# Output projection in six single-pass matmuls with a split Wo, and a new order on GpSimd

### Which function is being tuned?

```python
imp = (gelu(x @ W1 + b1) @ W2 + b2)[..., 0]
idx = sort(top_k(imp, 64))
k, v = split(x[idx] @ Wkv);  k = rope(k, idx);  q = rope(x @ Wq, positions)
scores = where(idx > position, -1e9, q @ k.T * HD ** -0.5)
attn = softmax(scores) * sigmoid(imp[idx])
x = layernorm(x + (attn @ v) @ Wo)
hdn = silu(x @ gate_w.T * gate_s) * (x @ up_w.T * up_s)
out = layernorm(x + hdn @ down_w.T * down_s)
```

### Which lines change?

The projection's operands are split into high and low halves, Wo by VectorE after the first selection's picks, oT with the high half copied by ScalarE and the low half subtracted by VectorE. VectorE's new instruction stands first in the step that projects the tile. `project` is six matmuls in place of four instructions, and waits for the low half; so do the transposes that reuse the bank. The halves lie in slots of `hid_hi` that are not yet in use. The values take both factors in one GpSimd instruction, without the product `gatem`. On GpSimd, the values of sequence 1 and norm 1 move ahead of the low halves of the down weights. In the second layernorm tile 6 moves from VectorE and ScalarE to GpSimd.

```diff
 def values(engine, ops, b):
-    engine.wait_ge(s_gatem, b + 1)
+    engine.wait_ge(s_gate, b + 1)
 ...
-        ops.tensor_scalar(vblk[:, b, :, j, 0:HD], v4, gatem[:, b, j:j + 1], None, ALU.mult).then_inc(s_vblk, 1)
+        ops.tensor_scalar(vblk[:, b, :, j, 0:HD], v4, gate_sel[:, b:b + 1], halfm[:, j:j + 1], ALU.mult, ALU.mult).then_inc(s_vblk, 1)
 # GpSimd
+    if g == 1:
+        values(pool, nc.gpsimd, 1)
+    norm1(g)
     if g <= DW_PIECES:
         low(dw_lo, dw, dw_hi, g - 1, DW_PIECES, s_dw_hi, s_dw_lo)
-    norm1(g)
-    if g == 1:
-        values(pool, nc.gpsimd, 1)
 ...
     shift2(G - 3)
+    pool.wait_ge(s_mv2, G - 1)
+    pool.tensor_scalar(ve2[:, :], mv2[:, G - 2, 1:2], EPS, 1.0, ALU.add, ALU.mult).then_inc(s_ve2, 1)
+    pool.wait_ge(s_ve2, 1)
+    pool.tensor_tensor(rs2[:, G - 2:G - 1], ve2[:, :], neghalf[:, :], ALU.pow).then_inc(s_rs2_pool, 1)
+    pool.wait_ge(s_rs2_pool, 1)
+    pool.tensor_scalar(x2[:, G - 2, :], y2[:, G - 2, :], mv2[:, G - 2, 0:1], rs2[:, G - 2:G - 1],
+                       ALU.subtract, ALU.mult).then_inc(s_x2_pool, 1)
 # ScalarE
-    act.activation(oT[:, g % 2, :, :], oT_bank[:, 0:D].rearrange("p (c t) -> p c t", c=DC),
+    act.activation(oT_hi[:, g % 2, :, :], oT_bank[:, 0:D].rearrange("p (c t) -> p c t", c=DC),
                    ACT.Copy).then_inc(s_oT, 1)
 # VectorE
-    dve.wait_ge(s_gate, b + 1)
-    v.tensor_scalar(gatem[:, b, :], halfm, gate_sel[:, b:b + 1], None, ALU.mult).then_inc(s_gatem, 1)
 ...
     pick(NT - 1)
+    dve.wait_ge(l_wo, 16)
+    v.tensor_copy(wo_hi[:, :, :], wo[:, :, :]).then_inc(s_wo_hi, 1)
+    dve.wait_ge(s_wo_hi, 1)
+    v.tensor_tensor(wo_lo[:, :, :], wo[:, :, :], wo_hi[:, :, :].bitcast(F32), ALU.subtract).then_inc(s_wo_lo, 1)
     keys(0)
 ...
+    def oT_rest(g):
+        dve.wait_ge(s_oT, g + 1)
+        if g >= 2:
+            dve.wait_ge(s_wo, g - 1)
+        v.tensor_tensor(oT_lo[:, g % 2, :, :], oT_bank[:, 0:D].rearrange("p (c t) -> p c t", c=DC),
+                        oT_hi[:, g % 2, :, :].bitcast(F32), ALU.subtract).then_inc(s_oTlo, 1)
     for step in range(STEPS):
+        g = tile_at(step, WO_LAG)
+        if g is not None:
+            oT_rest(g)
         if step == NORM_LAG:
 ...
     stats2(G - 1)
-    invert2(G - 2)
     aggregate2(G - 1)
-    last_norm(G - 2)
     invert2(G - 1)
     last_norm(G - 1)
 # TensorE
     if oT_before(g):
-        pe.wait_ge(s_oT, oT_before(g))
+        pe.wait_ge(s_oTlo, oT_before(g))
 ...
 def project(g):
-    pe.wait_ge(s_oT, g + 1)
+    pe.wait_ge(s_oTlo, g + 1)
 ...
-    for c in range(DC):
-        last = mm(wo_bank[:, 0:D], oT[:, g % 2, c, :], wo[:, c, :], start=c == 0, stop=c == DC - 1)
+    terms = [(o_part, w, c) for c in range(DC) for o_part, w in ((oT_hi, wo_hi), (oT_lo, wo_hi), (oT_hi, wo_lo))]
+    for n, (o_part, w, c) in enumerate(terms):
+        last = mm(wo_bank[:, 0:D], o_part[:, g % 2, c, :], w[:, c, :], start=n == 0, stop=n == len(terms) - 1)
     last.then_inc(s_wo, 1)
```

More of the change, by code:

```diff
@@ L137, in layer_kernel @@
         sel = sb("sel", [P, NB, SELW])
-        gatem = sb("gatem", [P, NB, 2])
         ks = sb("ks", [P, NB, KVH, HD])
@@ L157, in layer_kernel @@
         o = sb("o", [P, 2, D])
-        oT = sb("oT", [P, 2, DC, P])
+        oT_hi = sb("oT_hi", [P, 2, DC, P], F32R)
+        wo_hi, wo_lo = (hid_hi[:, SLOTS - n, :].rearrange("p (c d) -> p c d", c=DC) for n in (1, 2))
+        oT_lo = hid_hi[:, SLOTS - 3, :].rearrange("p (s c t) -> p s c t", s=2, c=DC)
         Y1_BUFS = 3
@@ L179, in layer_kernel @@
         rs2 = sb("rs2", [P, G])
+        ve2 = sb("ve2", [P, 1])
         nm2 = sb("nm2", [P, G])
@@ L188, in layer_kernel @@
         names = """warm xhi xlo xhi1 xlo1 wqkv_hi wqkv_lo gu_hi gu_lo dw_hi dw_lo lo_sum flagp flag order row identb ones eps half mb2 h hT impb imp ownp impc iotap rank S2 eg eg1 gate
-            qkv qraw qc qs qr qTp qT selp sel kc ks krep kT kblk gatem vblk maskT
-            scores nmax sh pr prTp prT pv rden o oTp oT wo y1 st1 mv1 ve1 rs1 nm1 x1 x1Tp x1T x1lo
-            gup sil hidf hhi hlo hlo_dve down z2 y2 y2_pool st2 mv2 sd2 rs2 nm2 x2 x2_last stored""".split()
+            qkv qraw qc qs qr qTp qT selp sel kc ks krep kT kblk vblk maskT
+            scores nmax sh pr prTp prT pv rden o oTp oT oTlo wo_hi wo_lo wo y1 st1 mv1 ve1 rs1 nm1 x1 x1Tp x1T x1lo
+            gup sil hidf hhi hlo hlo_dve down z2 y2 y2_pool st2 mv2 sd2 rs2 rs2_pool ve2 nm2 x2 x2_pool x2_last stored""".split()
         s = {n: sem("s_" + n) for n in names}
@@ L194, in layer_kernel @@
          s_gate, s_qkv, s_qraw, s_qc, s_qs, s_qr, s_qTp, s_qT, s_selp, s_sel, s_kc, s_ks, s_krep, s_kT,
-         s_kblk, s_gatem, s_vblk, s_maskT, s_scores, s_nmax, s_sh, s_pr, s_prTp, s_prT, s_pv, s_rden, s_o,
-         s_oTp, s_oT, s_wo, s_y1, s_st1, s_mv1, s_ve1, s_rs1, s_nm1, s_x1, s_x1Tp, s_x1T, s_x1lo, s_gup, s_sil,
-         s_hidf, s_hhi, s_hlo, s_hlo_dve, s_down, s_z2, s_y2, s_y2_pool, s_st2, s_mv2, s_sd2, s_rs2, s_nm2, s_x2, s_x2_last, s_stored) = (s[n] for n in names)
+         s_kblk, s_vblk, s_maskT, s_scores, s_nmax, s_sh, s_pr, s_prTp, s_prT, s_pv, s_rden, s_o,
+         s_oTp, s_oT, s_oTlo, s_wo_hi, s_wo_lo, s_wo, s_y1, s_st1, s_mv1, s_ve1, s_rs1, s_nm1, s_x1, s_x1Tp, s_x1T, s_x1lo, s_gup, s_sil,
+         s_hidf, s_hhi, s_hlo, s_hlo_dve, s_down, s_z2, s_y2, s_y2_pool, s_st2, s_mv2, s_sd2, s_rs2, s_rs2_pool, s_ve2, s_nm2, s_x2, s_x2_pool, s_x2_last, s_stored) = (s[n] for n in names)
         h_bank = [bank[0], bank[1]]
@@ L339, in _ @@
                     sp.wait_ge(s_x2, g + 1)
+                elif g == G - 2:
+                    sp.wait_ge(s_x2_pool, 1)
                 else:
-                    sp.wait_ge(s_x2_last, g - (G - 2) + 1)
+                    sp.wait_ge(s_x2_last, 1)
                 sp.dma_start(out_d[tok(g), :], x2[:, g, :]).then_inc(s_stored, 16)
@@ L616, in _ @@
                     norm2(g - 1)
+                    continue
                 act.wait_ge(s_mv2, g + 1)
@@ L798, in invert2 @@
             def invert2(g):
-                dve.wait_ge(s_sd2, g + 1)
+                dve.wait_ge(s_sd2, min(g + 1, G - 1))
                 v.reciprocal(rs2[:, g:g + 1], sd2[:, g:g + 1]).then_inc(s_rs2, 1)
@@ L831, in last_norm @@
             def last_norm(g):
-                dve.wait_ge(s_rs2, g + 1)
+                dve.wait_ge(s_rs2, G - 1)
                 v.tensor_scalar(x2[:, g, :], y2[:, g, :], mv2[:, g, 0:1], rs2[:, g:g + 1],
@@ L1001, in o_T @@
                 if g >= 1:
-                    pe.wait_ge(s_oT, g)
+                    pe.wait_ge(s_oTlo, g)
                 pe.wait_ge(s_qT, qT_before(g))
@@ L1015, in project @@
             def project(g):
-                pe.wait_ge(s_oT, g + 1)
+                pe.wait_ge(s_oTlo, g + 1)
                 if g == 0:
-                    pe.wait_ge(l_wo, 16)
+                    pe.wait_ge(s_wo_lo, 1)
                 pe.wait_ge(s_qT, min(G, (2 * g + WO_LAG - QT_AT) // 2 + 1))
-                for c in range(DC):
-                    last = mm(wo_bank[:, 0:D], oT[:, g % 2, c, :], wo[:, c, :], start=c == 0, stop=c == DC - 1)
+                terms = [(o_part, w, c) for c in range(DC) for o_part, w in ((oT_hi, wo_hi), (oT_lo, wo_hi), (oT_hi, wo_lo))]
+                for n, (o_part, w, c) in enumerate(terms):
+                    last = mm(wo_bank[:, 0:D], o_part[:, g % 2, c, :], w[:, c, :], start=n == 0, stop=n == len(terms) - 1)
                 last.then_inc(s_wo, 1)
```

### What did one profiled run look like?

How to read it: one execution, slowest core, us unless ns; L and a number is a source line. 1 busy time by engine, 2 the same in 40 slices (tenths; PEclk the granted TensorE clock), 3 DMA queues, 4 the chain that set the end, 5 groups by cost and what they waited for, 6 DMA issues and landing times.

```text
span 108.9 us, 2103 instructions
## 1 busy us (share of the span) xinstructions
PE 98.8 (91%) x657; PEld 78.9 (73%) x657; DVE 76.3 (70%) x185; ACT 67.2 (62%) x145; POOL 70.8 (65%) x111
## 2 busy tenths in 40 slices
PE   5949999999999999797999999999989999999910
PEld 2325998676887778584787889978868787899900
DVE  1059947768999999998477886175744684588882
ACT  5015557489949758494495556837475537786870
POOL 7200899999799999998935050506985444599830
PEclk9999999999999999999999999999999999999997
DMA  2999996000000000000000000000000000000334
GB/s 73 247 315 385 403 371 259 0 6 0 0 3 0 12 0 0 0 0 0 0 6 0 0 0 6 0 0 0 0 0 6 3 0 0 0 9 0 119 122 145
DMA packets 3899, 6.78 MB, mean 62 GB/s; under 512 B 1328, under 2 KB 2736, under 8 KB 3632
## 3 DMA queue, kind: packets, MB, share of 16 engines
q1 hardware_dynamic: 3744, 6.43, 17.2%
q10 hardware_dynamic: 144, 0.20, 0.7%
HBM read 5.59 MB, written 1.05 MB: 61 GB/s over the span
## 4 chain that ended last, share of the span: by engine, by line
PE 64%; DVE 9%; POOL 6%; issue 6%; ACT 6%; DMA 5%; POOLq 0%; DVEq 0%; ACTq 0%
PE bank L995 10%; PE bank L902 7%; PE bank L979 6%; PE twins L1041 6%; PE twins L1052 5%; DMA xT_mem<-xT_dram 5%; PE bank L1052 5%; PE bank L913 4%; PE twins L968 4%; PE bank L1041 4%; PE bank L1021 3%; PE twins L965 2%; PE bank L942 2%; PE twins L876 2%; DVE nmax L759 1%
## 5 line engine op out<-in xcount | busy, mean ns | idle before, releaser
L995 PE MATMUL bank<-vblk,prT 128*128 128x34 f32 x128 | 15.9, 269 | 1.3 <-ACT prT L566 0.8
L995 PEld LDWEIGHTS bank<-vblk,prT 128*128 128x128 f32 x128 | 15.6, 192 | 1.9 <-ACT prT L566 1.0
L290 DVE SCALAR_TENSOR_TENSOR sh<-twins,early,pr 128x512 f32<-128x512 f32 (+1 forms) x12 | 9.0, 750 | 11.2 <-ACT pr L500 11.0
L500 ACT ACTIVATE pr<-twins,early 128x512 f32<-128x512 f32 (+1 forms) x12 | 8.2, 685 | 9.5 <-PE twins L1052 9.5
L759 DVE TENSOR_REDUCE nmax<-twins 128x8 f32<-128x512 f32 x16 | 10.9, 683 | 3.7 <-PE twins L968 3.7
L406 POOL TENSOR_TENSOR hid_lo<-sh,hid_hi 128x512 fp32r<-128x512 f32 x7 | 9.0, 1291 | 6.1 <-ACT hid_hi L506 6.0
L1041 PE MATMUL twins<-xT_hi,gu_hi 128*128 128x512 f32 x44 | 12.7, 406 | 0.0
L566 ACT ACTIVATE prT<-bank 128x512 f32<-128x512 f32 x16 | 9.6, 598 | 4.3 <-PE bank L979 4.2
L1052 PE MATMUL twins<-xT_lo,gu_hi 128*128 128x512 f32 x44 | 12.0, 391 | 0.0
L590 ACT ACTIVATE pr<-sh 128x512 f32<-128x512 f32 x16 | 10.1, 631 | 3.0 <-DVE sh L763 2.8
L763 DVE TENSOR_TENSOR sh<-twins,nmax 128x512 f32<-128x512 f32 x16 | 11.1, 692 | 0.5
(11 more groups left out here) (132 smaller groups left out, 248.9 us busy)
## 6 DMA issues: line engine op xcount, KB each, us to landing
ffn_mem<-gu_dram SPq DMA_DIRECT2D x1, 1408.0 KB, 8.2
xT_mem<-xT_dram SPq DMA_DIRECT2D x2, 512.0 KB, 6.3
xT_mem<-x_dram SPq DMA_DIRECT2D x1, 1024.0 KB, 5.3
out_dram<-ffn_mem SPq DMA_DIRECT2D x8, 128.0 KB, 1.7
ffn_mem<-dw_dram SPq DMA_DIRECT2D x1, 768.0 KB, 9.6
wqkv<-wqkv_dram SPq DMA_DIRECT2D x1, 384.0 KB, 6.1
wo<-wo_dram SPq DMA_DIRECT2D x1, 256.0 KB, 6.8
early<-early_dram ACTq DMA_DIRECT2D x1, 199.0 KB, 2.6
```

Source lines behind the costliest of these rows:

```text
L290: nc.vector.scalar_tensor_tensor(out=hidf[0:rows, n % 3, :], in0=up, scalar=us[0:rows, i:i + 1], in1=sil[0:rows, n % 2, :], op0=ALU.mult, ...
L995: last = mm(pv_bank[:, at:at + 2 * (HD + 1)], prT[:, k % 3, j, :], vblk[:, g // NT, kv, :, :], start=True, stop=True)
```

### How long did it take before?

| | |
|---|---|
| median of three runs | 110.23 us (110.11 to 110.27) |
| profiled execution, its own time | 110.63 us |
| its span in the profile | 108.9 us |
| TensorE matmul, busy | 98.8 us (91%) |
| VectorE, busy | 76.3 us (70%) |
| ScalarE, busy | 67.2 us (62%) |
| GpSimd, busy | 70.8 us (65%) |
| chain that ended last | TensorE 64%, VectorE 9%, GpSimd 6%, ScalarE 6%, DMA 5% |

### Did it help?

The edit cost 7.5% of the run time.

| | before | after |
|---|---|---|
| median | 110.25 us (110.11 to 110.27) | 118.4 us (118.18 to 119.25) |
| ratio to before | 1 | 1.0754 (1.0723 to 1.0785) |
| profiled execution, its own time | 110.63 us | 121.06 us |
| its span | 108.9 us | 119.3 us |
| mean granted TensorE clock | 0.994 | 0.951 |

The change made the kernel 7.5% slower, by 8.3 us.

A forecast was written before the change was run, and what follows sets the result against it. It took TensorE as otherwise full around tile 6 and VectorE as the full engine in steps 6 and 8. Its sum, 1.9 - 0.4 + 0.8 + 0.5 - 1.0 - 0.4 - 0.1 = 1.3 us more, gave 111.5 us, between 110.3 and 112.6.

The forecast's parts named there:

- Tile 6's subtraction behind the first hidden unit, a hole of 2.1 us: Tile 6's projection begins only near 72.55 us; the hole costs 1.9 us net of the cheaper matmuls.
- The 0.4 us set against it: Part of tile 6's 1.9 us returns, because TensorE now idles shortly before the second batch's units.
- it stands behind all VectorE work of the step before: oT's low half, about 0.4 us, opens a step on VectorE; applied to tile 6 and the first hidden unit.
- Steps 6 and 8, 0.8 us for VectorE's work: In steps 6 and 8 VectorE is the full engine, so two subtractions add about 0.8 us.
- steps 10 and 12, 0.5 us for the query transposes: Step 10's transposes wait for the subtraction too; steps 10 and 12 add 0.5 us net of cheaper projections.
- The earlier values, 1.0 us: The weighing at 51.88 us starts as GpSimd's values end; having them earlier returns up to 0.97 us.
- the last norms, 0.1 us: The last norms, at the kernel's end, give back 0.1 us.
- The cheaper matmuls, 0.22 us a tile: Projection: six single-pass matmuls take 0.72 us against four instructions' 0.94 us; at most 1.8 us over eight tiles.
- 0.4 us in steps 14 and 16: The projections in steps 14 and 16 return 0.4 us.

### Why was the prediction wrong?

The forecast was slower, by 1.3 us, to 111.5 us; measured were 8.3 us, 118.4 us. The direction and one of the places were right, the size was far off, and several terms of the sum failed.

The main cause is the wait of TensorE for the new low half of oT (the transposed attention result), which VectorE subtracts in program order behind older work. With the old projection and all else of the change the kernel took 110.38 us; with the six matmuls but no subtraction 110.04 us; with a subtraction in the same place for which nobody waits 111.43 us; with the waits 118.4 us. So 7.1 of the 8.3 us hang on waiting, the half clock behind the waits included, at most 1.3 us on VectorE's work, and the matmuls themselves are a small gain. Most of the waiting hangs on two places: moving the subtractions of tiles 6 and 7 ahead of a hidden unit (VectorE's product in the feed-forward part, which waits for ScalarE's Silu), one place each in VectorE's order, took the kernel from 118.4 to 113.18 us.

Term by term, where a step is a stage of the pipeline, two to a tile:

- *Tile 6's subtraction behind the first hidden unit, a hole of 2.1 us.* Right: 2.06 us. The 0.4 us set against it is about right too: a wait of 0.33 us for GpSimd's layernorm, at 80.7 us before, is gone.
- *Tile 7.* This is a term that the sum left out. Its subtraction stands behind a hidden unit in the same way, and TensorE idled another 1.89 us. The rule "it stands behind all VectorE work of the step before" was written down and then applied to one of the two tiles for which that work is a hidden unit.
- *Steps 6 and 8, 0.8 us for VectorE's work, and steps 10 and 12, 0.5 us for the query transposes.* Mis-sized, by the wait that was counted for the later pair only. The transposes, which reuse the PSUM bank of oT, waited in all four: 1.13 and 1.37 us in steps 6 and 8, 0.52 and 0.48 us in steps 10 and 12, 3.5 us together. A transpose for the next tile stands early in its step, and waits for ScalarE's copy, VectorE's older work and the subtraction one after another. What these waits are worth in the end is only bounded: with the two late tiles mended the kernel still took 2.8 us more than with the old projection, and a variant whose transposes waited for ScalarE alone still took 112.98 us; it won 2.3 us by tile 3 and had 0.8 us of that left at tile 7. Where all of that remainder goes is not settled.
- *TensorE's clock.* Not in the sum at all. Behind holes the granted clock fell from 1.00 to 0.50, from 2.4 to 1.2 GHz, in two stretches of the profiled execution. With useless matmuls in the holes it stayed full and the kernel took 116.85 us: about 1.5 us at least are the clock's. The Trainium skill (TensorE: Matmul & The Clock Gate, Part 1) says that the clock is gated at half or at full rate by how busy the engine has been; the stretch at 0.50 agrees. The fall is not the same in every kernel: with tiles 6 and 7 mended the waits of steps 6 to 12 stayed at 3.5 us, and the clock of that profile stayed full behind them.
- *The earlier values, 1.0 us, and the last norms, 0.1 us.* The first was read rightly in its cause: the weighing in step 11 lost its wait, although the profile had named a ScalarE copy as its releaser. Its size was read from the weight load, which stood idle for 0.97 us; the matmuls stood idle for 0.76 us. But the kernel with only these parts of the change took 110.38 us, 0.3 us more than before: by the two traces 0.8 us was won up to the last matmul and 1.0 us lost behind it, where GpSimd's operation on tile 6 took 1.23 us and ended after VectorE's. The norms were a cost, not a gain of 0.1 us. A second cost was put at nothing: the low halves of the down weights, now later on GpSimd, held ScalarE for 1.50 us and TensorE behind it for 0.47 us.
- *The cheaper matmuls, 0.22 us a tile, and 0.4 us in steps 14 and 16.* Over-sized. In the chain of waits six matmuls took 0.79 us against 0.94 us, 0.15 us a tile; over all eight tiles the kernel without the subtraction took 110.04 us, 0.3 us less than with the old projection. And step 16 gave nothing back: its projection waited 0.59 us for its own subtraction.

That slower came out is no luck, since the hole behind the hidden unit was forecast and came; the size failed because the same wait was not followed for the other tiles, and because what the clock does behind a hole was left out.

### What carries over to other kernels?

An instruction put in front of a matmul costs not only its duration but the time until its engine, in program order, reaches it: find the instruction ahead of it in the new order, ask what that one waits for, and do it for every tile, not for one. When several holes open in a stretch where TensorE was full, look at the granted clock too, since what follows a hole may run at half rate: here, from 45 to 48 us, 16 instructions instead of 26 or more. And try moving the instruction one place before giving up the idea: here two changed places, for tiles 6 and 7, were worth 5.3 of 8.3 us.

### What did the hardware show that was not expected?

A small VectorE operation on SBUF can take as long as GpSimd's operation beside it. In a variant in which VectorE made the high half of oT too, its copy of 128x256 took 0.28 us as a rule and 1.31 us beside a GpSimd subtraction. In the kernel before, a product of 128x2 that the change removed took 0.23 us for the first sequence; for the second it took 1.76 us, and ended as GpSimd's 1.69 us did:

```profile
41.24 1.76 DVE L672 TENSOR_SCALAR gatem<-const,gate_sel 128x2 f32<-128x2 f32 x1
...
41.28 1.69 POOL L393 TENSOR_TENSOR gu_lo<-ffn_mem,gu_hi 128x704 fp32r<-128x704 f32 x1
```

The new form of the values has no such instruction. That was not forecast, and what it is worth by itself no run shows. The Trainium skill (SBUF — State Buffer, Who interferes with whom) says that the two engines share a pair of SBUF ports, which, when VectorE uses its mode with two ports, one of them holds for a whole instruction while the other is blocked; these two pairs agree with it. A third pair stays open: GpSimd's 128x256 normalization takes 0.55 us in the first layernorm and 1.23 us at the end, beside VectorE's of 0.56 us (0.41 us in the kernel before, where VectorE makes both). The two GpSimd instructions differ in their operands, and no run has the second one alone.
